# More pads ahead of the block reads, GpSimd's second-stage work one step sooner, and the last four roots on ScalarE

## What was changed

SP fills 8 pads and ACT 9 ahead of the reads, where it was 4 and 7. SP reads blocks 0 to 3 with no pad in between, and then one pad behind each of blocks 4 to 14; before, one stood behind each of blocks 0 to 16. The place of block 0 is loaded into a register before the wait for the scatters. POOL takes its root at three steps behind the block where it was four, and DVE's normal and POOL's scatter come at seven where it was eight. For blocks 88 to 91 DVE aggregates the moments of each block by itself, and ACT makes the root as exp(-0.5 ln(v + eps)), a block at a time, after its last step of the block loop and a load of the table.

```diff
-LATE = 4 + BATCH
-PADS_SP, PADS_FIRST = 4, 11
+LATE = 3 + BATCH
+ENDING = BLOCKS - BATCH
+PADS_SP, PADS_FIRST, READS_FIRST = 8, 17, 4
...
+        o_log = sb("o_log", [P, RING3])
...
+        s_olog = sem("s_olog")
...
+        def roots_of(b):
+
+            return ENDING // BATCH + b - ENDING + 1
...
             sp.wait_ge(s_edge, 80)
+            sp.wait_ge(s_planned, 2)
+
+            def row_of(b):
+
+                return sp.value_load(plan_i[0:1, 0, bass.ds(b, 1)], min_val=0, max_val=NULL)
+
+            first_row = row_of(0)
             for i in range(RING):
                 sp.wait_ge(s_queue[i], 16 * G * (C // G // RING))
-            sp.wait_ge(s_planned, 2)
...
-                    if isinstance(b, int) and b < PAIRS:
+                    if b < PAIRS:
                         sp.wait_ge(s_pad[b], 16)
                     wait(sp, s_back[rb], ring_count(b - RING3, rb, RING3, 16))
-                    row = sp.value_load(plan_i[0:1, 0, bass.ds(b, 1)], min_val=0, max_val=NULL)
+                    row = row_of(b) if b > 0 else first_row
                     sp.dma_start(xs[:, rb], queue_dram[bass.ds(row, BS), :]).then_inc(s_xs[rb], 16)
-                    if isinstance(b, int) and b + PADS_FIRST < PAIRS:
-                        fill(sp, b + PADS_FIRST)
+                    j = b - READS_FIRST + PADS_FIRST
+                    if PADS_FIRST <= j < PAIRS:
+                        fill(sp, j)
...
-                b, rb = t - 4, (r - 4) % RING3
-                if has(b) and batch_of(b, rb):
+                b, rb = t - 3, (r - 3) % RING3
+                if has(b, ENDING) and batch_of(b, rb):
                     first = rb - rb % BATCH
                     pool.wait_ge(s_ove, batches(b, rb))
...
+            def moments_of_last(b, rb):
+
+                dve.wait_ge(s_ost, b + 1)
+                dve.bn_aggr(o_mv[:, rb], o_st[:, rb]).then_inc(s_omv, 1)
+
...
-                dve.wait_ge(s_ors, b // BATCH + 1)
+                dve.wait_ge(s_ors, b // BATCH + 1 if b < ENDING else roots_of(b))
...
                     moments(b, rb)
-                    if batch_of(b, rb):
+                    if b >= ENDING:
+                        moments_of_last(b, rb)
+                    elif batch_of(b, rb):
                         moments_of_batch(b, rb)
                         block_variances(b, rb)
...
+            act.preload_act_table_set(EXP_LN)
+            for b in range(ENDING, BLOCKS):
+                rb = b % RING3
+                act.wait_ge(s_omv, roots_of(b))
+                act.activation(o_log[:, rb:rb + 1], o_mv[:, rb, 1:2], ACT.Ln, bias=eps_out).then_inc(s_olog, 1)
+                act.wait_ge(s_olog, b - ENDING + 1)
+                act.activation(o_rs[:, rb:rb + 1], o_log[:, rb:rb + 1], ACT.Exp, scale=-0.5).then_inc(s_ors, 1)
```

## The program it belongs to

```python
x = _layernorm(x + _L0_attn_ref(x, ...))          # windows of 3 tokens, 16 heads
...
logits = xt @ gate_w.T                            # 8 experts, the best two of each token
scores = softmax(logits); top_scores, sel = top_k(scores, 2)
routed_in = xt[token_idx] * top_scores_sorted[:, None]
for e in range(8):
    m = (eid == e)[:, None]
    xe = where(m, routed_in, 0.0)
    h = silu(xe @ w1[e]) * (xe @ w3[e])
    out_routed = out_routed + where(m, h @ w2[e], 0.0)
out = (silu(xt @ w1s[0]) * (xt @ w3s[0])) @ w2s[0]
out = out.at[token_idx].add(out_routed)
x = _layernorm(x + out)                           # mean and variance of each row
```

## Where the time went without the edit

| What | Before |
|---|---|
| time, median of 3 runs | 481.51 us (477.72 to 482.16) |
| time of the profiled execution | 480.71 us |
| its span in the trace | 478.9 us |
| busy: PE, DVE, ACT, POOL | 86%, 75%, 69%, 59% |
| chain of waits: PE, ACT, issue, DVE, SP's queue, POOL | 47%, 12%, 8%, 7%, 6%, 5% |
| output scatters on POOL (L565) | 92, mean 1.007 us |
| second-stage roots on POOL (L560) | 23, mean 1.061 us |
| block reads (SP), pads (SP, ACT) | 92, 22 and 7 |

### Its profile

One profiled execution on the slowest core, in us unless ns is written; L12 is line 12 of the kernel. 1 busy time (PEld: TensorE's weight loads), 2 busy tenths in 40 slices (PEclk: granted clock), 3 DMA queues, 4 the chain that ended last, 5 costly groups with the idle time before them and its releaser, 6 DMA issues.

```text
span 478.9 us, 10865 instructions
## 1 busy us (share of the span) xinstructions
PE 410.6 (86%) x2630; PEld 330.6 (69%) x2630; DVE 359.4 (75%) x1591; ACT 329.2 (69%) x822; POOL 281.6 (59%) x281
## 2 busy tenths in 40 slices
PE   2577988989999999997998867989999999999920
PEld 0345767777778787776886525667898889888910
DVE  5277677899999999989789912557888888888850
ACT  1345599999999999997799403556766676666710
POOL 2023233355887788887765740146777777777772
PEclk9799999999999999999799987999999999999965
DMA  6421011110222221111121354445444343443200
GB/s 185 163 76 57 23 40 49 46 29 18 90 90 89 74 83 54 55 39 68 57 79 49 111 200 123 114 134 136 111 111 113 111 112 105 121 121 98 71 0 0
DMA packets 28948, 40.79 MB, mean 85 GB/s; under 512 B 5402, under 2 KB 21542, under 8 KB 28762
## 3 DMA queue, kind: packets, MB, share of 16 engines
q1 hardware_dynamic: 21866, 26.43, 19.6%
q0 software_dynamic: 6016, 12.74, 7.5%
q10 hardware_dynamic: 1008, 0.93, 0.6%
HBM read 23.50 MB, written 18.41 MB: 88 GB/s over the span
## 4 chain that ended last, share of the span: by engine, by line
PE 47%; ACT 12%; issue 8%; DVE 7%; SPq 6%; POOL 5%; DMA 1%; POOLq 0%; ACTq 0%; DVEq 0%
PE ps_kv L1651 7%; PE ps_kv L1652 7%; PE ps_kv L1367 3%; ACT xh L1100 3%; PE ps_y L1661 3%; ACT x1g L1110 2%; PE ps_z L1337 2%; PE ps_y L1337 2%; PE ps_q L1337 2%; PE ps_t L1375 2%; PE ps_y L1662 2%; PE ps_t L1644 2%; PE ps_z L1668 2%; PE ps_q L1662 2%; PE ps_q L1661 2%
## 5 line engine op out<-in xcount | busy, mean ns | idle before, releaser
L565 POOL DMA_INDIRECT out<-xs x92 | 92.6, 1007 | 48.1 <-DVE xs L1045 30.3
L493 POOL TENSOR_TENSOR pv<-kv,prob 128x512 f32<-128x512 f32 x48 | 50.7, 1082 | 86.5 <-DVE prob L748 86.5
L1313 ACT ACTIVATE silu<-ps_kv,xs 128x128 f32<-128x128 f32 x184 | 57.5, 364 | 45.8 <-PE ps_kv L1652 45.0
L1013 DVE SCALAR_TENSOR_TENSOR hid<-ps_kv,xs,silu 128x128 f32<-128x128 f32 x184 | 55.8, 345 | 17.1 <-ACT silu L1313 17.1
L1651 PE MATMUL ps_kv<-wall,xsT 128*128 x184 | 57.4, 394 | 0.6 <-issue 0.3
L1652 PE MATMUL ps_kv<-wall,xsT 128*128 x184 | 55.7, 385 | 0.0
L482 POOL DMA_INDIRECT queue_dram<-x1g,slot x36 | 35.4, 983 | 9.6 <-issue 9.0
L1306 ACT ACTIVATE xsT<-ps_t 128x128 f32<-128x128 f32 x92 | 25.1, 273 | 20.4 <-PE ps_t L1644 20.3
L1652 PEld LDWEIGHTS ps_kv<-wall,xsT 128*128 128x128 f32 x184 | 35.5, 194 | 5.2 <-issue 0.2
L560 POOL TENSOR_TENSOR o_rs<-o_ve,minus_half 128x4 f32<-128x4 f32 x23 | 24.4, 1061 | 23.2 <-DVE o_ve L1040 23.1
L1045 DVE TENSOR_SCALAR xs<-xs,o_mv,o_rs 128x128 f32<-128x128 f32 x92 | 31.9, 350 | 8.1 <-POOL o_rs L560 7.7
(11 more groups left out here) (197 smaller groups left out, 1118.3 us busy)
## 6 DMA issues: line engine op xcount, KB each, us to landing
xs<-queue_dram SPq DMA_DIRECT2D x92, 130.0 KB, 2.1
x_both<-in_L_attn_input_feature SPq DMA_DIRECT2D x31, 256.0 KB, 3.0
queue_dram<-pad SPq DMA_DIRECT2D x22, 130.0 KB, 2.2
wall<-in_experts SPq DMA_DIRECT2D x1, 1728.0 KB, 11.0
out<-xs POOLq DMA_INDIRECT x92, 2.4
queue_dram<-x1g,slot POOLq DMA_INDIRECT x64, 2.6
queue_dram<-pad ACTq DMA_DIRECT2D x7, 130.0 KB, 2.9
packed<-in_packed SPq DMA_DIRECT2D x1, 674.5 KB, 3.7
```

What stands on the lines that cost most here:

```text
L493: ins = pool.tensor_tensor(pv[:, j].rearrange("p g (h d) -> p g h d", h=HEADS), kv[:, G * rg + j:G * rg + j + G, 1].rearrange("p g (h d) - ...
L565: pool.indirect_dma_start(out_rows, bass.IndirectOffsetOnAxis(ap=xs[:, rb, WHERE:WHERE + 1].bitcast(U32), axis=0), xs[:, rb, D:2 * D], Non ...
L1013: ins = dve.scalar_tensor_tensor(hid[:, q, k], ps_h[q][:, 2 * k + 1], xs[:, rb, SCORE + k:SCORE + k + 1], silu[:, q, k], ALU.mult, ALU.mult)
L1313: ins = act.activation(silu[:, q, k], ps_h[q][:, 2 * k], ACT.Silu, scale=xs[:, rb, SCORE + k:SCORE + k + 1])
```

## On the chip

The edit saved 1.0% of the run time.

| What | Before | After |
|---|---|---|
| time, median of 9 runs each | 479.45 us (477.72 to 484.01) | 475.92 us (471.39 to 476.87) |
| ratio, with its 95% interval | 1 | 0.9897 (0.9857 to 0.9936) |
| time of the profiled execution, its span | 480.71, 478.9 us | 471.39, 469.5 us |
| busy: PE, DVE, ACT, POOL | 86%, 75%, 69%, 59% | 86%, 77%, 71%, 60% |
| writes of a pad's rows on SP (one of them for no pair), on ACT | 22, 7 | 20, 9 |

What follows compares the result with a forecast made beforehand. SyncE's issues bound the second stage's start, then TensorE at 1.64 us a block, and POOL the end. 5.3 us at the start and 2.5 to 3 at the end, about 8, took 481.5 to 473.5 us (469.5 to 478.5).

Steps and rivals of the forecast that it cites:

- The end: End of the second stage, POOL the limit behind the last root: 2.5 to 3 us gained.
- the root costs POOL: End of the second stage: the last root leaves POOL, worth 1.06 us and the gap behind it.
- The scatters a step sooner: End of the second stage: sooner scatters fill a POOL that waited some 1.06 us for DVE at 455.
- ScalarE's table load and four roots: End of the second stage: they end while POOL still scatters.
- The start: Start of the second stage, SyncE's reads and pads the limit: block 17 turned at about 319.3, 5.3 us sooner than 324.60.
- SP's first read: Start of the second stage: starts at about 285.2, as SyncE's four more pads end about when the scatters have landed.
- four reads alone: Start of the second stage: four reads go out without pads, at 1.1 us each.
- eleven pairs of a read and a pad: Start of the second stage: eleven reads with a pad at 2.2 us each, so read 15 goes out at 313.8.
- its landing: Start of the second stage: read 15 lands 2.2 us after it goes out at 313.8.
- two blocks of PE: Start of the second stage, behind read 15's landing: two TensorE blocks, 1.64 us each, bring block 17 to about 319.3.
- The strongest way to the other side: Second stage: DVE waits up to 0.7 us for the root in 22 batches, about 488 us; slower by over 1%: 0.07.

## Review

### Why the prediction was right in the main, and where it was off

The forecast was 473.5 us, a gain of 8 us, with a range of 469.5 to 478.5; the kernel takes 475.92 us, within it. The gain is smaller: 4.9 us by the ratio (3.1 to 6.9), and 6.2 us in the traces. Part of the agreement in time is luck, as the forecast started from 481.51 us, the median of three runs of the kernel before, and nine runs of it have 479.45. Trace times below that stand "behind the sum" count from the start of DVE's last sum of the first stage; a block's "turn" is PE's first step with it.

**The main cause of the outcome** is what was argued: SP's list of reads and pads at the start of the second stage lets PE become the limit sooner, which brings PE's turn of the last block 3.2 us sooner, and POOL's list of root and scatters at the end is 3.0 us shorter behind that turn. With the changed pads and reads alone the kernel took 477.08 us (ratio 0.9922), with the last block's turn 3.8 us sooner and nothing given back behind it. With the changed root and scatters alone it took 478.08 us (0.9937), with the end 3.0 us shorter and the last turn 0.2 us later. In the traces the two ends add up to within 0.4 us (3.8 - 0.2 + 3.0 apart, 6.2 together). By the times, 3.7 and 3.0 us apart stand against 4.9 together, which its interval up to 6.9 just allows.

**The end: right in size, one term for another reason.** 2.5 to 3 us were forecast and 2.99 measured (16.30 to 13.31 us from the last block's turn to the last scatter). With the root put back on POOL and all else as changed, the end took 14.36 us: the root costs POOL 1.05 us, as forecast. The scatters a step sooner are worth 1.94. The forecast had about 1.06 for them, from a wait of POOL for DVE that they would fill. That wait is still there, with 0.84 us for 1.06. What changed is that it ends 2.07 us sooner, 0.59 us behind the last turn and not 2.66, and POOL has no break from there on. The terms as priced add up to 2.3 or 2.4 us, so that the sum of 2.5 to 3 met the 2.99 is in part luck. ScalarE's table load and four roots lie beside POOL's scatters and cost nothing.

**The start: the mechanism was right, the size was not.** The forecast let SP's first read start at 285.2, added up four reads alone and eleven pairs of a read and a pad to read 15, its landing, and two blocks of PE, and had block 17 turned 5.3 us sooner. 3.6 came. Put on the clock of the trace before (3.20 us are added, as the sum starts that much earlier after), block 17 was to be turned at 319.3 and was at 323.4. The 4.1 us are four terms:

- The first read was to start at 285.2 and started at 286.4: 1.2 us. The forecast had the scatters land as before, and SyncE's four more pads end by then. Both failed, and the landing is the larger part. With seventeen pads ahead the last scatter landed 5.0 us behind its start, not 3.54, so at 286.0 on this clock where it was 284.5 before; where a read waited for the landing, it followed 0.16 us behind. SyncE's eight pads took 9.55 us, 1.32 apart, where the four before were 1.18 apart, and held the read for some 0.2 us more. With two of them moved to ScalarE the first read came 1.4 us sooner, and the kernel took 472.73 us (ratio 0.9813). The Trainium skill, page "DMA: Bandwidth & Descriptors", section "Issuing engines are not separate DMA queues", says that issuing from several engines saves the sequencer's time to issue and no more, as all run on the same 16 DMA engines. The traces fit that: with two pads moved SyncE's pads ended 2.9 us sooner (8.55 us behind the sum, not 11.46), but the first read then waited 1.3 us for the scatters. Of the 1.4 us, about 0.5 is that the scatters of that run started sooner behind the sum, in a first stage that the edit does not touch; how the rest divides between SyncE's issues and a faster landing (4.35 us) is open.
- From the first read to read 15 it took 29.7 us, not 28.6: 1.1 us, of which 0.6 is one pair that took 2.82 us (301.00 to 303.82). The kernel before has such a pair too (2.83 us, 307.83 to 310.66), so the 2.2 us for every pair left it out.
- Read 15 was turned 3.07 us after its start, not 2.2: 0.9 us.
- Blocks 15 to 17 took 4.24 us, not twice 1.64: 1.0 us. Behind PE's last wait for a read its next two blocks came 2.1 us apart, and only then 1.64. In the kernel before, too, the first step behind that wait took 2.4 us (324.60 to 327.04). The granted clock is 1.00 in both places; the reason is open.

**A slip in the reading** hid more than half of that, which is luck. The prediction took the turn at 324.60 for block 17. It is block 16, the seventeenth; block 17 was turned at 327.04, 2.4 us later. So the true forecast of that sum was 7.7 us, and 7.7 - 4.1 is the 3.6 that came.

**The start's two halves nearly add up, but the pads cost at the first read.** Counted from the sum, the last turn came 2.6 us sooner with seventeen pads ahead and no reads alone, 3.2 us with the old eleven pads ahead and four reads alone, and 3.2 us with both. Counted from the first read to the turn of block 23, where PE is the limit in all of them, it is 3.4, 2.4 and 4.3 us (4.8 to 5.2 in three other traces with both). The first read itself stands at 12.29 us behind the sum with seventeen pads ahead and at 10.40 with eleven, in two traces with the same clock in the first stage and the place of block 0 loaded early in both. So the six more pads ahead put it back by 1.9 us. These are single traces.

**The strongest way to the other side did not happen.** DVE was to wait for a root one step sooner, up to 15 us in all. Waits of all engines in the second stage, before (who, for whom, us in total, times, longest):

```profile
POOL out L565 <- DVE xs L1045: 30.3, 29, 4.2
POOL o_rs L560 <- DVE o_ve L1040: 23.1, 1, 23.1
DVE xs L1045 <- POOL o_rs L560: 7.7, 17, 3.1
```

and after:

```profile
POOL o_rs L574 <- DVE o_ve L1059: 24.8, 13, 21.4
POOL out L579 <- DVE xs L1064: 18.6, 19, 1.8
DVE xs L1064 <- POOL o_rs L574: 0.7, 1, 0.7
```

DVE's waits for the root fell from 7.7 us in 17 waits to 0.7 in one. The case rested on POOL being in a scatter when the variances come. But the scatter ahead of the root also comes a step sooner, so POOL mostly stands free: twelve more times it is POOL that waits for the variances, 3.4 us in all beside the first long wait. That this is the work of the step sooner, two runs bear out: with the changed pads and reads alone DVE's waits for the root were still 7.7 us in 17, and with the step sooner and the last root on POOL they were 2.2 us in 3.

### What to carry to other kernels

Where one engine's list of issues is the limit at the start of a stage, count its issues up to the block at which the next engine takes over, and count that block by its index. When issues are moved ahead of a wait, price what they do to the wait itself: here six more pads ahead took 3.4 us off the way behind the first read and put the first read back by 1.9, where SyncE, with eight pads to issue for four, was the last to come to it. Compare two traces from an event that the change can't touch, before putting a difference of spans down to the change, and see whether a second such event keeps its distance from the first: here it moved by 0.5 us.

### What was not expected of the hardware

The first stage, the same in all kernels here, varied by 6.4 us, more than the change brought, and the granted clock goes with it. Stretches of three traces (us, busy us of PE, its weight loads, DVE, ACT and POOL, then granted clock, DMA share, GB/s); before:

```profile
180.00:270.00 90.00, 82.84 (x573) 65.66 (x571) 80.86 (x400) 78.56 (x161) 68.83 (x65) 0.96 0.18 62
```

after:

```profile
180.00:270.00 90.00, 80.85 (x574) 63.04 (x574) 82.89 (x409) 78.62 (x161) 69.43 (x66) 1.00 0.19 65
```

with six pads on SyncE and eleven on ScalarE:

```profile
180.00:270.00 90.00, 82.75 (x562) 65.06 (x561) 79.17 (x389) 79.14 (x163) 67.32 (x63) 0.94 0.18 60
```

In the eight traces the first stage's last sum starts at 270.66, 271.33 and 271.90 where this clock was 1.00, at 273.86 twice where it was 0.96, and at 276.11, 276.46 and 277.03 where it was 0.94. A lower mean is a part of the stretch at the lower of the two levels: in the kernel before, the granted clock is 0.50 (1.2 GHz) from 228 to 234 us and 1.00 (2.4 GHz) from 222 to 227, where the changed kernel stays at 1.00 throughout. What makes it fall in some executions was not tried.

The scatters' landing stretched with the pads ahead. With eleven pads the last scatter landed 3.54 us behind its start before, 3.62 with the end alone changed and 3.19 with four reads alone. With seventeen it was 5.0 in the changed kernel, 5.80 with the start alone and 4.35 with six pads on SyncE. In the 11 us that begin about at the first stage's last sum the DMA engines' share of busy time was 0.64 before and 0.76 in the changed kernel. Why the landing differs among kernels with the same number of pads is open.
